# A graph-attention layer with a feed-forward part: a ring of eight for the feed-forward weights, and another check of them

## What was changed

- The feed-forward units go in turn through two rings of four: a second one (`stage_b`, `w_hi_b`, `w_lo_b`) in the space of q and k, and the old one. The hidden activations move to `f_in_*` and `w3_in_*`.
- The high parts wait for their load and for the unit eight back to be used. Three low parts go to VectorE, the other thirteen to GpSimd, behind the second layernorm.
- The check is the absolute maximum of the low part, two units share a flag, and TensorE waits for the high part alone.
- The output layer's second half is done node by node, each node signalled as it ends.

```diff
+DVE_LOWS = 3
+        at[0] = keys_end - 4 * KT * NODES * 4
+        stage_b = place("stage_b", [P, RING, FEAT], F32, 4)
+        w_hi_b = place("w_hi_b", [P, RING, FEAT], F32R, 4)
+        w_lo_b = place("w_lo_b", [P, RING, FEAT], F32R, 4)
...
+        def ffn_ring(u):
+            return ((stage_b, w_hi_b, w_lo_b), (stage, w_hi, w_lo))[(u - U_F1) // RING % 2]
...
# GpSimd
-            pool.wait_ge(lo_ready, U_F1)
-            for u in range(U_F1, UNITS):
-                split_ahead(u // RING, u % RING - AHEAD)
+            pool.wait_ge(normed_2, 4)
+            for u in range(U_F1 + DVE_LOWS, UNITS):
+                st, hi, lo = ffn_ring(u)
+                pool.wait_ge(ffn_hi, u - U_F1 + 1)
+                pool.tensor_tensor(lo[:, u % RING], st[:, u % RING], f32(hi[:, u % RING]), ALU.subtract).then_inc(ffn_lo, 1)
...
# ScalarE
+            def ffn_split_hi(u):
+                n = u - U_F1
+                if n // RING % 2 == 0:
+                    act.wait_ge(wb_in[n % RING], 16 * (n // (2 * RING) + 1))
+                else:
+                    act.wait_ge(w_in[n % RING], 16 * (u // RING - n // (2 * RING)))
+                act.wait_ge(unit_used, U_WO + 1 if n < RING else u - 2 * RING + 1 + 1)
+                st, hi, _ = ffn_ring(u)
+                nc.scalar.activation(hi[:, n % RING], st[:, n % RING], ACT.Copy).then_inc(ffn_hi, 1)
...
# VectorE
             def check(u):
                 n = u - U_F1
-                dve.wait_ge(hi_ready, u + 1)
-                if n >= RING:
-                    dve.wait_ge(checked, n - RING + 1)
-                nc.vector.scalar_tensor_tensor(
-                    out=unequal[:, u % RING], in0=stage[:, u % RING], scalar=0.0, in1=f32(w_hi[:, u % RING]),
-                    op0=ALU.add, op1=ALU.not_equal, accum_out=inexact[:, n:n + 1]).then_inc(checked, 1)
+                if n < DVE_LOWS:
+                    dve.wait_ge(ffn_own, n + 1)
+                else:
+                    dve.wait_ge(ffn_lo, n - DVE_LOWS + 1)
+                nc.vector.tensor_reduce(inexact[:, n:n + 1], f32(ffn_ring(u)[2][:, n % RING]), AX.X, ALU.max,
+                                        apply_absolute_value=True).then_inc(checked, 1)
...
             for j in range(4):
-                for u in (U_F1 + 2 * j, U_F1 + 2 * j + 1):
-                    check(u + AHEAD)
-                    flag(u + 1)
+                check(U_F1 + RING + 2 * j)
+                flag(j + 1)
                 dve.wait_ge(f_act, j + 1)
                 dve.wait_ge(unit_used, U_F1 + 2 * j + 2 + 1)
...
+                check(U_F1 + RING + 2 * j + 1)
                 hidden_lo(j)
             for n in range(4, 12):
-                if n % 2 == 0:
-                    check(U_H1 + n // 2 - 2 + AHEAD)
-                    flag(U_H1 + n // 2 - 2 + 1)
+                if n < 8:
+                    check(U_W3 + n - 4)
+                if n in (7, 11):
+                    flag(5 + (n - 7) // 4)
                 hidden_lo(n)
-            check(UNITS - 1)
-            for u in range(U_W3 + 1, UNITS):
-                flag(u)
+            flag(7)
...
# TensorE
-                    pe.wait_ge(lo_ready, u + 1)
+                    pe.wait_ge(ffn_hi, u - U_F1 + 1)
...
+            pe.wait_ge(ffn_hi, FFN_UNITS)
+            for s in range(NT):
+                out_part(1, s, 0, 0, 0)
+            where_inexact(7, out_low(1))
+            for s in range(NT):
+                for pair in range(2):
+                    for k2 in range(2):
+                        for m in range(2):
+                            if pair or k2 or m:
+                                last = out_part(1, s, pair, k2, m)
+                last.then_inc(tok_done, 1)
```

More of the change, by code:

```diff
@@ L29 @@
 ACT = mybir.ActivationFunctionType
+AX = mybir.AxisListType
 P = 128
@@ L157, in gnn_ffn @@
         ffn_h = place("ffn_h", [P, 2, NODES], F32, 4)
-        unequal = place("unequal", [P, RING, FEAT], BF16, 2)
         yt = place("yt", [P, 2 * NT, HALF], F32, 4)
+        assert at[0] <= nc.sbuf_usable_end, at[0]
+        at[0] = keys_end - 4 * KT * NODES * 4
+        stage_b = place("stage_b", [P, RING, FEAT], F32, 4)
+        w_hi_b = place("w_hi_b", [P, RING, FEAT], F32R, 4)
+        w_lo_b = place("w_lo_b", [P, RING, FEAT], F32R, 4)
+        assert at[0] <= keys_end, at[0]
+        f_in_hi = place("f_in_hi", [P, 8, NODES], F32R, 4)
+        f_in_lo = place("f_in_lo", [P, 8, NODES], F32R, 4)
+        assert at[0] <= keys_end + NT * HEADS * 2 * HD * 4, at[0]
+        at[0] = keys_end - 6 * KT * NODES * 4
+        w3_in_hi = place("w3_in_hi", [P, 4, NODES], F32R, 4)
+        w3_in_lo = place("w3_in_lo", [P, 4, NODES], F32R, 4)
+        assert at[0] <= keys_end - 5 * KT * NODES * 4, at[0]
         bank = [ctx.enter_context(nc.psum_tensor(f"bank{b}", [P, HALF], F32)) for b in range(8)]
@@ L175, in gnn_ffn @@
         w_in = [sem(f"w_in{r}") for r in range(RING)]
+        wb_in = [sem(f"wb_in{r}") for r in range(RING)]
+        ffn_hi = sem("ffn_hi")
+        ffn_lo = sem("ffn_lo")
+        ffn_own = sem("ffn_own")
         consts = sem("consts")
@@ L248, in ahead, with flag_cell, ffn_act @@
             return RING * g + uu + AHEAD, (uu + AHEAD) % RING, g + 1 + (uu + AHEAD) // RING
-        def flag_cell(u):
-            b = 6 if u == U_F1 else 4 if u <= U_W3 else 0
-            return bank[b][0:1, u - U_F1:u - U_F1 + 1]
+        def flag_cell(q):
+            b = 6 if q == 0 else 4 if q < FFN_UNITS // 2 - 1 else 0
+            return bank[b][0:1, q:q + 1]
+        def ffn_ring(u):
+            return ((stage_b, w_hi_b, w_lo_b), (stage, w_hi, w_lo))[(u - U_F1) // RING % 2]
+        def ffn_act(n):
+            return (f_in_hi[:, n], f_in_lo[:, n]) if n < 8 else (w3_in_hi[:, n - 8], w3_in_lo[:, n - 8])
         block = ctx.enter_context(nc.Block())
@@ L322, in _ @@
             load(12, 3)
[L323 to L327, removed]
+            sp.wait_ge(unit_used, U_WO + 1)
+            for uu in range(RING):
+                sp.dma_start(stage_b[:, uu], weights[U_F1 + uu]).then_inc(wb_in[uu], 16)
             sp.wait_ge(xbo, NT)
             sp.dma_start(rowvec[:], w3_s.partition_broadcast(P)).then_inc(w3s_in, 16)
+            for uu in range(RING):
+                sp.wait_ge(lo_ready, U_F1 - RING + uu + 1)
+                sp.dma_start(stage[:, uu], weights[U_F1 + RING + uu]).then_inc(w_in[uu], 16)
+            for uu in range(RING):
+                sp.wait_ge(checked, uu + 1)
+                sp.dma_start(stage_b[:, uu], weights[U_F1 + 2 * RING + uu]).then_inc(wb_in[uu], 16)
+            for uu in range(RING):
+                sp.wait_ge(checked, RING + uu + 1)
+                sp.dma_start(stage[:, uu], weights[U_F1 + 3 * RING + uu]).then_inc(w_in[uu], 16)
             for n in range(2 * NT):
@@ L552, in _, with hidden_hi @@
             attention(3, True)
-            for n in range(1, 7):
-                split_ahead(12 + n // RING, n % RING)
+            def ffn_split_hi(u):
[7 more added lines that the diff above has]
+                nc.scalar.activation(hi[:, n % RING], st[:, n % RING], ACT.Copy).then_inc(ffn_hi, 1)
+            split_ahead(12, 1)
+            split_ahead(12, 2)
+            ffn_split_hi(U_F1)
+            split_ahead(12, 3)
+            ffn_split_hi(U_F1 + 1)
+            split_ahead(13, 0)
+            ffn_split_hi(U_F1 + 2)
+            ffn_split_hi(U_F1 + 3)
+            ffn_split_hi(U_F1 + 4)
+            ffn_split_hi(U_F1 + 5)
             layernorm(1)
             turned_hi(1)
-            split_ahead(13, 3)
-            def hidden_hi(n, tile):
+            ffn_split_hi(U_F1 + 6)
+            ffn_split_hi(U_F1 + 7)
+            def hidden_hi(n):
                 act.wait_ge(f_mul, n + 1) if n < 4 else act.wait_ge(f_act, n + 1)
                 src = ffn_h if n < 4 else ffn_g
-                nc.scalar.activation(qk_hi[:, tile], src[:, n % 2], ACT.Copy).then_inc(f_hi, 1)
+                nc.scalar.activation(ffn_act(n)[0], src[:, n % 2], ACT.Copy).then_inc(f_hi, 1)
             for j in range(4):
-                split_ahead(14 + j // 2, 2 * (j % 2))
                 act.wait_ge(unit_used, U_F1 + 2 * j + 1 + 1)
@@ L570, in _ @@
                                      scale=col[:, C_S1 + j:C_S1 + j + 1]).then_inc(f_act, 1)
-                split_ahead(14 + j // 2, 2 * (j % 2) + 1)
-                hidden_hi(j, j)
+                ffn_split_hi(U_F1 + 2 * RING + 2 * j)
+                hidden_hi(j)
+                ffn_split_hi(U_F1 + 2 * RING + 2 * j + 1)
             for n in range(4, 12):
                 layer, o = (n - 4) // 4, n % 4
-                if n % 2 == 0 and n // 2 - 2 + U_H1 + AHEAD < UNITS:
-                    split_ahead(16, n // 2 - 2)
                 if n % 2:
@@ L583, in _ @@
                                      scale=col[:, C_H1 + n - 4:C_H1 + n - 3]).then_inc(f_act, 1)
-                hidden_hi(n, n)
-            split_ahead(17, 0)
+                hidden_hi(n)
         @block.vector
@@ L868, in residual, with ffn_split_lo, check, flag @@
```

(101 more changed lines are left out.)

## The program it belongs to

```python
x = x + gnn(_layernorm(x), ...)
def _tlin(x, w, s):
    return jnp.einsum('bsi,oi->bso', x, w) * s
h = silu(_tlin(x, w1_w, w1_s)) * _tlin(x, w2_w, w2_s)      # 1024 -> 512
h = gelu(_tlin(h, h1_w, h1_s))                             # 512 -> 512
h = gelu(_tlin(h, h2_w, h2_s))                             # 512 -> 512
x = x + _tlin(h, w3_w, w3_s)                               # 512 -> 1024
```

## The kernel as it stood

| | before |
|---|---|
| median of 3 runs | 423.62 us (423.48 to 425.25) |
| span of the profiled execution | 427.8 us |
| PE busy | 364.3 us (85%) |
| DVE busy | 329.5 us (77%) |
| POOL busy | 222.8 us (52%) |
| ACT busy | 207.9 us (49%) |
| on the chain that ended last | PE 51%, DVE 20%, issue 10%, ACT 8% |

### Profiler output for the unedited kernel

One profiled execution on the slowest core, in us unless ns is written; L12 is line 12 of the kernel. 1 busy time (PEld: TensorE's weight loads), 2 busy tenths in 40 slices (PEclk: granted clock), 3 DMA queues, 4 the chain that ended last, 5 costly groups with the idle time before them and its releaser, 6 DMA issues.

```text
span 427.8 us, 6211 instructions
## 1 busy us (share of the span) xinstructions
PE 364.3 (85%) x1934; PEld 332.3 (78%) x1934; DVE 329.5 (77%) x783; ACT 207.9 (49%) x366; POOL 222.8 (52%) x160
## 2 busy tenths in 40 slices
PE   5699999999999996005999999998999987986865
PEld 5599988899999995005999889898778866884754
DVE  4999999999999953005688779779757589889775
ACT  3674334343333433003778878878754463428410
POOL 2264468765867787766253343433500607967420
PEclk9699999999999999555999999999999988989679
DMA  8865685567554354002133234143204403334003
GB/s 314 287 209 199 107 262 155 170 222 239 215 168 148 106 176 137 1 0 57 49 88 122 65 86 136 49 124 98 95 5 149 144 3 110 136 108 190 2 21 127
DMA packets 18333, 54.32 MB, mean 127 GB/s; under 512 B 5504, under 2 KB 5632, under 8 KB 17536
## 3 DMA queue, kind: packets, MB, share of 16 engines
q1 hardware_dynamic: 14528, 52.47, 37.8%
q0 software_dynamic: 3360, 1.24, 1.4%
q10 hardware_dynamic: 416, 0.25, 0.2%
HBM read 48.53 MB, written 2.26 MB: 119 GB/s over the span
## 4 chain that ended last, share of the span: by engine, by line
PE 51%; DVE 20%; issue 10%; ACT 8%; DMA 6%; POOL 4%; DVEq 1%; ACTq 0%; POOLq 0%
PE bank L979 24%; PE bank L993 13%; DMA table<-evalue,cell 4%; DVE unequal L884 4%; POOL table L374 4%; PE bank L1193 4%; PE bank L1083 3%; DVE prob L796 3%; PE bank L1060 2%; PE bank L1232 2%; ACT w_hi L415 2%; PE bank L1073 2%; DVE qk_lo L913 2%; DVE stats L604 1%; ACT q L498 1%
## 5 line engine op out<-in xcount | busy, mean ns | idle before, releaser
L388 POOL TENSOR_TENSOR w_lo<-stage,w_hi 128x1024 fp32r<-128x1024 f32 x30 | 83.3, 2783 | 103.2 <-ACT w_hi L415 103.1
L374 POOL DMA_INDIRECT table<-evalue,cell x96 | 107.8, 1123 | 46.8 <-issue 22.0
L415 ACT ACTIVATE w_hi<-stage 128x1024 fp32r<-128x1024 f32 x72 | 75.8, 1058 | 25.9 <-PE bank L993 19.2
L704 DVE SCALAR_TENSOR_TENSOR junk<-rows,ecode,later 128x512 bf16<-128x512 f32 (+1 forms) x96 | 66.4, 741 | 0.0
L979 PE MATMUL bank<-xt_hi,w_hi 128*128 128x384 f32 x184 | 61.6, 335 | 0.2 <-POOL w_lo L355 0.2
L979 PE MATMUL bank<-xt_hi,w_lo 128*128 128x384 f32 x184 | 61.5, 334 | 0.0
L979 PE MATMUL bank<-xt_lo,w_hi 128*128 128x384 f32 x184 | 61.5, 334 | 0.0
L595 DVE TENSOR_TENSOR w_lo<-stage,w_hi 128x1024 fp32r<-128x1024 f32 x39 | 47.8, 1228 | 2.8 <-ACT w_hi L415 2.8
L504 ACT ACTIVATE prob<-prob,negmax 128x384 f32<-128x384 f32 x48 | 29.2, 610 | 41.9 <-DVE negmax L796 41.7
L796 DVE CUSTOM_DVE_ANT_0 prob<-bank,mask 128x384 f32<-128x384 f32 x48 | 24.6, 547 | 29.9 <-DMA mask<-table 29.9
L979 PE MATMUL bank<-qk_hi,w_lo 128*128 128x384 f32 x128 | 44.2, 346 | 0.0
(11 more groups left out here) (131 smaller groups left out, 816.7 us busy)
## 6 DMA issues: line engine op xcount, KB each, us to landing
stage<-in_weights SPq DMA_DIRECT2D x72, 512.0 KB, 3.5
rows<-codes SPq DMA_DIRECT2D x5, 1216.0 KB, 7.5
xs<-in_x SPq DMA_DIRECT2D x3, 512.0 KB, 5.0
table<-evalue,cell POOLq DMA_INDIRECT x96
k_hi<-k_hi SPq DMA_DIRECT2D x8, 192.0 KB, 4.3
k_lo<-k_lo SPq DMA_DIRECT2D x8, 192.0 KB, 4.6
out<-yt SPq DMA_DIRECT2D x6, 256.0 KB, 2.0
rows<-codes SPq DMA_DIRECT2D x1, 1024.0 KB, 5.5
```

What stands on the lines that cost most here:

```text
L374: pool.indirect_dma_start(out=table, out_offset=bass.IndirectOffsetOnAxis(ap=cell[:, t:t + 1], axis=0), in_=evalue[:, t:t + 1], in_offset= ...
L388: pool.tensor_tensor(w_lo[:, slot], stage[:, slot], f32(w_hi[:, slot]), ALU.subtract).then_inc(lo_ready, 1)
L415: nc.scalar.activation(w_hi[:, slot], stage[:, slot], ACT.Copy).then_inc(hi_ready, 1)
L704: nc.vector.scalar_tensor_tensor(out=junk[:, d, 0:w], in0=rows[:, g % 2, lo:lo + w], scalar=ecode[:, t:t + 1], in1=later[:, 0:w], op0=ALU. ...
```

## A guess before measuring

After the change GpSimd's low parts, or else TensorE's products, were taken to limit the feed-forward part. Gains of 10, 3.3, 1 and 1 us, less 1 us, took 14.3 off 423.6: about 409 us, between 403 and 416.

## On the chip

Change in run time: -4.4%.

| | before | after |
|---|---|---|
| median time of 4 runs | 423.59 us | 405.03 us (404.73 to 406.77) |
| ratio | | 0.9564, 95% interval 0.9538 to 0.959 |
| span of the profiled execution | 427.8 us | 405.0 us |
| DVE busy | 329.5 us | 311.1 us |
| POOL busy | 222.8 us | 202.7 us |

The kernel became 18.6 us faster. The profiled execution of before was a long one (427.8 us), so the two spans differ by 22.8 us; differences of stretches read from these two traces add up to that and not to 18.6.

What follows compares the result with a forecast made beforehand.

Steps and rivals of the forecast that it cites:

- Eight slots let the high parts run far ahead and so take the checks off the lockstep.: Feed-forward part: eight slots instead of four free the checks, 2.47 us each on VectorE, from running in step with GpSimd.
- A check takes 1.22 us where nothing competes, and a maximum over one operand takes about 1.2 us, also beside GpSimd.: Checks on VectorE: a one-operand maximum takes the uncontended check's time, about 1.2 us, because slowdown should hit two-SBUF-input operations.
- the strongest way to the other side: Maximum slowed to 3.3 us, checks waiting for GpSimd, 5 us more before the layernorm: 427 us; chance of slower 0.03.
- GpSimd then sets the limit: First hidden layer ends near 390 us against 398.5 us before, or near 386 us at TensorE's pace; 10 us taken off.
- The first branch: GpSimd's thirteen low parts at 3.08 us last from 347.8 until 388 us; the first hidden layer ends near 390 us.
- the second: If less contention makes GpSimd faster, TensorE's own products limit the first hidden layer's end near 386 us.
- The check ahead of the output layer gives 3.3 us.: Output layer: TensorE's wait for a check goes away, a gain of 3.3 us.
- A clock that drops less gives 1 us.: A clock that drops less was claimed to gain 1 us.
- The last half node by node saves about 1 us.: Behind the last products: one node's 1.3 us instead of three nodes' 4.1 us, less the products' spread, saves about 1 us.
- Three more low parts and a check on VectorE ahead of the layernorm cost 1 us.: Before the second layernorm: about 5 us of added VectorE work goes into gaps that nearly hold it, costing 1 us.

## Review

### Why the prediction came out right, and where its sum did not

**The main cause.** Before, VectorE and GpSimd held each other up. The old check of the weights and the subtraction on GpSimd each read two SBUF operands; side by side the check took up to 3.4 us instead of 1.2 us and the subtraction 3.1 us on average instead of 2.4 us, and TensorE waited for the flags. Shown by three runs: with GpSimd's subtractions cut to an eighth (the rest of the low parts left out) and everything else as before, the kernel took 408.3 us beside 425.2 us; with a check that reads the high part alone (the comparison left out), in the old ring of four, 410.8 us; with the ring of eight and the old check, 417.1 us, its gated layer as slow as before (36.7 us against 36.5 us). The change as a whole took 405.0 us beside 423.6 us.

The Trainium skill (SBUF — State Buffer, section "Who interferes with whom") says that a VectorE instruction with two SBUF inputs contends with a GpSimd instruction that reads SBUF, and that `tensor_reduce` never contends on trn2. The same page (section "Summary: rules for kernel authors") says of such a pair that the second one to be issued is blocked until the first has finished. The traces agree: all sixteen maxima of the kernel after took 1.205 to 1.220 us, ten of them during subtractions, while with the old check a comparison and a low part of 128x384 both grew by the same 2.2 us, and each ended 1.1 us and 0.4 us after the subtraction that had begun ahead of it.

The forecast was 409 us with a range from 403 to 416. The main mechanism held, but three terms of the sum were off, and all of them the same way, so 405 us is nearer the range's lower end. Step by step:

- *Eight slots let the high parts run far ahead and so take the checks off the lockstep.* In the gated layer they did not: with the ring of eight and the old check it took 36.7 us and VectorE had no gap, while four slots with the cheap check let it run in 27.1 us. In the gated layer the cheaper check did it.
- *A check takes 1.22 us where nothing competes, and a maximum over one operand takes about 1.2 us, also beside GpSimd.* The time was right, 1.21 us, and the strongest way to the other side, a maximum slowed to 3.3 us, did not come.
- *GpSimd then sets the limit: thirteen low parts at 3.08 us last until 388 us, and the first hidden layer ends near 390 us; or GpSimd gets faster and TensorE's products end it near 386 us. So 10 us are gained.* The first branch failed, the second came out. The 3.08 us already held the waits for VectorE's comparisons; without them a low part takes about 2.5 us, and GpSimd ended at 378.3 us. The gated layer went at TensorE's pace, two units in 5.9 us with the sums, and the first hidden layer's last low part ended at 384.5 us, which is 386.0 us with the 1.5 us by which this trace was early. The gain up to there was 398.5 - 386.0 = 12.5 us; the 10 us lay between the two branches.
- *The check ahead of the output layer gives 3.3 us.* Right in size: the first twelve products of the output layer and the wait behind them took 6.6 us before and 3.0 us after, so 3.6 us. The kernel with the ring of eight and the old check also lost this wait (its first twelve products took 3.0 us), because GpSimd was nearly done by then: here the deeper ring, with its order and shared flags, is a cure of its own.
- *A clock that drops less gives 1 us.* Much too small, and the term that was off the most. In the profiled execution the second hidden layer gave 1.8 us with the same twenty products (granted clock 0.61 before, 1.00 after), and the 36 products behind the wait 2.6 us (0.75 and 1.00). That these 2.6 us are the clock and not the new order shows in the kernel with the cheap check and the old output layer: at a granted clock of 1.00 its 36 products took 8.5 us, as after, and not 11.0 us. TensorE's waits thus cost twice before: their own length, and slower products behind them (0.43 us apart instead of 0.23 us in the output layer).
- *The last half node by node saves about 1 us.* Right: from the end of the last product to the end of the span the kernel before took 4.8 us and the kernel after 3.9 us. The two kernels of the experiments with the old order took 4.8 and 4.7 us, the one with the new order and the old check 4.0 us.
- *Three more low parts and a check on VectorE ahead of the layernorm cost 1 us.* They cost nothing: VectorE still waited 0.94 us for TensorE before the layernorm's first residual. The trace even reached the layernorm's end 1.5 us earlier, which is no gain of the change: the two kernels with the old code ahead of that point (with the cheap check, and with the short subtractions) reached the first `xt_lo` at 347.0 and 345.0 us, against 346.8 us.

Two rows were misread, though no term of the sum hung on them. A chain row of 3.42 us, taken for two checks, is one check and the read of its counter. And the check of 1.22 us at 336.21 us, taken for one beside which nothing competes, had this subtraction beside it (timeline of GpSimd before, start us, us, instruction):

```profile
336.25 3.43 POOL L388 TENSOR_TENSOR w_lo<-stage,w_hi 128x1024 fp32r<-128x1024 f32 x1 [0.65 <-ACT w_hi L415]
```

The check had begun 0.04 us ahead and kept its 1.22 us; the subtraction took 3.43 us instead of 2.4 us.

The terms read from the traces make about 21 us, the times 18.6 us; the profiled execution of before was longer than its timed runs, and where in the feed-forward part the difference lies stays open; the clock's share may be smaller in the timed runs. Between the cheap check alone (ratio 0.966) and the whole change (0.9564) lies about 1%; the traces put 1.6 us of it in the output layer (0.9 us behind the last product, where the last half is done node by node, and 0.7 us in the wait for the last flags), and 0.9 us in the gated layer. How it divides among ring, shared flags and order was not run apart.

### What to carry to other kernels

When an instruction takes twice as long in one stretch as in another, look at what the neighbouring engine does in the fast one before deepening a buffer: here one operand fewer in a small check (425.2 to 410.8 us) gave back most of what looked like a ring that was too short. A duration measured beside a competitor must not be carried over to a forecast in which that competitor is gone; it is an upper bound. A wait of TensorE is to be priced with the slower products behind it: here a wait of some 3.5 us was followed by 36 products that took 2.6 us more. A deeper ring helped where it moved the competitor's work out of the stretch that has to be fast.

### What the runs showed that was not expected

- The slowdown went both ways: a subtraction of 128x1024 on GpSimd took about 2.4 us where VectorE read at most one SBUF operand, 2.43 us on average in the kernel with the one-operand check and the ring of four, and 3.08 us with the comparison.
- Which of the two was held up went by which began first. In the trace before, six checks that began 0.04 to 0.11 us ahead of a subtraction took 1.22 to 1.23 us, and those subtractions 3.37 to 3.43 us; two checks that began 0.07 and 0.09 us behind one took 3.41 and 3.38 us.
- A subtraction of 128 columns on GpSimd took 0.46 us alone and 1.50 us when it began just behind a comparison on VectorE of 1.23 us: it waited for nearly the whole of it.
